# First head pairs started from split loads and products of ones; value products of a head pair gathered into two column-group runs

## The diff under test

The step list is rewritten for every batch but the last. Before, a pair's value product of chunk jc stood behind score chunk jc+1, so four runs of column-group products lay between the score chunks. Now the previous pair's last two value products and its row sums stand behind score chunk 0, and this pair's first two behind chunk 2; the first maximum stands behind chunk 1, the next two behind chunk 2, the last behind the value products. The step that spreads the reciprocals over rows (rzb) is a step of its own.

In the opening x is loaded first, wmod and the weights in parts. Two modulation columns are made before the first pair and six later, the first layernorm's application moves from ScalarE to VectorE, the gate step behind the first score chunk, the second V half and the next projection between and behind the maxima. Products of ones, 16 before the first columns for 11, and 6, 4 and 4 more, stand where TensorE would wait.

```diff
-WARM = 11
+WARM, WARM_VE, WARM_RSTD, WARM_HT = 16, 6, 4, 4
...
+    def pair(k, p):
+        maxima, turned = ahead(k, p)
+        prev = (k, p - 1) if p else (k - 1, PAIRS - 1)
+        def beside(spot):
+            if k:
+                for s in {(1, "sc0"): [("out0",), ("ln", 1)], (1, "max1"): [("lnb", 1)], (2, "sc0"): [("ht", 1)],
+                          (2, "max3"): [("count",)],
+                          (3, "sc0"): [("full",)] if k == EARLY else []}.get((p, spot), ()):
+                    add(k - 1, *s)
+            for s in {(0, "sc0"): [("load",)], (1, "end"): [("ln", 0)], (2, "sc0"): [("scb",)],
+                      (2, "max1"): [("lnb", 0)], (2, "pv"): [("ht", 0)], (3, "max3"): [("gates",)],
+                      (3, "end"): [("xp",)]}.get((p, spot), ()):
+                add(k + 1, *s)
+        add(k, "sc0", p, 0)
+        beside("sc0")
+        if k == p == 0:
+            add(0, "gates")
+            add(0, "xp")
+        if k == 0 and p in (1, 2):
+            add(0, "init", 2 + p)
+        if prev[0] >= 0:
+            add(prev[0], "pv0", prev[1], 2)
+            add(prev[0], "pv0", prev[1], 3)
+            add(prev[0], "z0", prev[1])
+        if 0 < PAIRS * k + p <= E1:
+            add(k, "expert", PAIRS * k + p - 1)
+        add(k, "sc0", p, 1)
+        add(k, "sum0", p, 1)
+        steps.append(maxima[0])
+        beside("max1")
+        add(k, "sc0", p, 2)
+        add(k, "sum0", p, 2)
+        steps.extend(maxima[1:3])
+        if p == 0 and k:
+            add(k, "v0", 0)
+            add(k, "v0", 1)
+        beside("max3")
+        add(k, "pv0", p, 0)
+        add(k, "pv0", p, 1)
+        steps.append(maxima[3])
+        if prev[0] >= 0:
+            add(prev[0], "zt", prev[1])
+        beside("pv")
+        add(k, "sc0", p, 3)
+        add(k, "sum0", p, 3)
+        steps.append(turned)
+        if prev[0] >= 0:
+            add(prev[0], "rzb", prev[1])
+            add(prev[0], "rz0", prev[1])
+        project(k, p)
+        beside("end")
...
-    for s in (("load",), ("init", 0), ("ln", 0), ("lnb", 0), ("init", 1), ("ht", 0), ("scb",),
-              ("proj0", 0), ("v0", 0), ("v0", 1), ("gates",), ("xp",)):
+    for s in (("load",), ("init", 0), ("ln", 0), ("init", 1), ("lnb", 0), ("init", 5), ("ht", 0), ("scb",),
+              ("init", 7), ("proj0", 0), ("v0", 0), ("max0", 0, 0), ("init", 6), ("max0", 0, 1), ("v0", 1),
+              ("max0", 0, 2), ("max0", 0, 3), ("proj0", 1), ("init", 2)):
         add(0, *s)
-    for i in range(4):
-        add(0, "max0", 0, i)
-    add(0, "proj0", 1)
-    add(0, "init", 2)
     add(0, "mt0", 0)
     for k in range(total):
         for p in range(PAIRS):
+            if k < last:
+                pair(k, p)
+                continue
             maxima, turned = ahead(k, p)
             prev = (k, p - 1) if p else (k - 1, PAIRS - 1)
             for jc in range(NC):
                 add(k, "sc0", p, jc)
                 if jc:
                     add(k, "sum0", p, jc)
-                elif prev[0] >= 0:
+                else:
+                    if p == 0:
+                        add(prev[0], "pv0", prev[1], NC - 2)
                     add(prev[0], "pv0", prev[1], NC - 1)
-                if p == jc == 0 and k:
+                if p == jc == 0:
                     add(k, "v0", 0)
                     add(k, "v0", 1)
                 if jc:
                     add(k, "pv0", p, jc - 1)
-                if k == 0 and (p, jc) in ((1, 0), (2, 0)):
-                    add(0, "init", 2 + p)
-                if jc == 1 and prev[0] >= 0:
+                if jc == 1:
                     add(prev[0], "z0", prev[1])
-                if jc == 1 and 0 < PAIRS * k + p <= E1:
-                    add(k, "expert", PAIRS * k + p - 1)
                 if jc in (1, 2):
                     n = len(maxima) // 2
                     steps.extend(maxima[n * (jc - 1):n * jc])
                 if jc == 3:
                     steps.append(turned)
-                    if prev[0] >= 0:
-                        add(prev[0], "zt", prev[1])
+                    add(prev[0], "zt", prev[1])
+                    add(prev[0], "rzb", prev[1])
                     project(k, p)
-                if k:
-                    after0(k - 1, (p, jc))
-                if k < last:
-                    before0(k + 1, (p, jc))
-                else:
-                    before1(first, (p, jc))
-            if prev[0] >= 0:
-                add(prev[0], "rz0", prev[1])
+                after0(k - 1, (p, jc))
+                before1(first, (p, jc))
+            add(prev[0], "rz0", prev[1])
...
+            sp.dma_start(xin[:, :, :], xv[0]).then_inc(x_in.sem, 16)
             sp.dma_start(craw, cT).then_inc(s_c, 16)
-            sp.dma_start(xin[:, :, :], xv[0]).then_inc(x_in.sem, 16)
-            for l in range(2):
-                sp.dma_start(rawm.rearrange("p (l k) d -> p l k d", l=2)[:, :, 2 * l:2 * l + 2, :],
-                             wmod[:, :, 3 * l:3 * l + 2, :]).then_inc(s_mod, 16)
-            sp.dma_start(raw0, wqkv0).then_inc(s_wq, 16)
+            sp.dma_start(rawm[:, 0:2, :], wmod[:, 0, 0:2, :]).then_inc(s_mod0, 16)
+            for q, landed in zip(w0_parts, s_wq):
+                sp.dma_start(raw0[:, q], wqkv0[:, q]).then_inc(landed, 16)
+            sp.dma_start(rawm[:, 4:6, :], wmod[:, 1, 0:2, :]).then_inc(s_mod, 16)
+            sp.dma_start(rawm.rearrange("p (l k) d -> p l k d", l=2)[:, :, 2:4, :],
+                         wmod[:, :, 3:5, :]).then_inc(s_mod, 16)
...
-                if n == 1:
-                    act.wait_ge(s_wq, 16)
-                    for q in w0_parts:
-                        act.activation(w0[:, 0, q], raw0[:, q], COPY).then_inc(s_whi, 1)
+                for part in {1: (0, 1), 5: (2,)}.get(n, ()):
+                    act.wait_ge(s_wq[part], 16)
+                    q = w0_parts[part]
+                    act.activation(w0[:, 0, q], raw0[:, q], COPY).then_inc(s_whi, 1)
+                if n == 6:
+                    act.wait_ge(s_pm, 2)
+                    mp = O[:, 0:6 * B].rearrange("p (k b) -> p k b", k=6)
+                    act.activation(modc[:, 2::2, :], mp[:, 0::2, :], COPY).then_inc(s_modc, 1)
+                    act.activation(modc[:, 3::2, :], mp[:, 1::2, :], ID, bias=1.0).then_inc(s_modc, 1)
...
-            def zt_step(ph, p):
+            def rzb_step(ph, p):
...
-                    mp = side[:, 0, 0:8 * B].rearrange("p (k b) -> p k b", k=8)
-                    dve.tensor_copy(modc[:, 0::2, :], mp[:, 0::2, :]).then_inc(s_modc, 1)
-                    dve.tensor_scalar(modc[:, 1::2, :], mp[:, 1::2, :], 1.0, None, ALU.add).then_inc(s_modc, 1)
-                    for done, q in enumerate(w0_parts, 1):
-                        dve.wait_ge(s_whi, done)
-                        dve.tensor_tensor(w0[:, 1, q], raw0[:, q], as32(w0[:, 0, q]), ALU.subtract).then_inc(s_w0, 1)
+                    mp = side[:, 0, 0:2 * B].rearrange("p (k b) -> p k b", k=2)
+                    dve.tensor_copy(modc[:, 0, :], mp[:, 0, :]).then_inc(s_modc, 1)
+                    dve.tensor_scalar(modc[:, 1, :], mp[:, 1, :], 1.0, None, ALU.add).then_inc(s_modc, 1)
+                for part in {1: (0,), 5: (1, 2)}.get(n, ()):
+                    q = w0_parts[part]
+                    dve.wait_ge(s_whi, part + 1)
+                    dve.tensor_tensor(w0[:, 1, q], raw0[:, q], as32(w0[:, 0, q]), ALU.subtract).then_inc(s_w0, 1)
...
+            def lnb(ph, n):
+                if ph.k or n:
+                    return
+                dve.wait_ge(rstd_up[0].sem, rstd_up[0].at(ph.path, 0))
+                for c in range(NC):
+                    i = dve.tensor_scalar(nrm[:, c, :], xin[:, c, :], rstd[:, c:c + 1], shift[:, c:c + 1],
+                                          ALU.mult, ALU.add)
+                i.then_inc(nrm_up[0].sem, 1)
...
-            for _ in range(WARM):
-                mm(O[:, 0:P], ones[:, :], ones[:, :])
+            def busy(n):
+                for _ in range(n):
+                    mm(O[:, 0:P], ones[:, :], ones[:, :])
+            busy(WARM)
             pe.wait_ge(s_silu, 2)
-            pe.wait_ge(s_mod, 32)
-            mp = side[:, 0, 0:8 * B].rearrange("p (k b) -> p k b", k=8)
-            for k in range(8):
-                i = mm(mp[:, k, :], rawm[:, k, :], sT[:, k // 4, :])
+            pe.wait_ge(s_mod0, 16)
+            mp = side[:, 0, 0:2 * B].rearrange("p (k b) -> p k b", k=2)
+            for k in range(2):
+                i = mm(mp[:, k, :], rawm[:, k, :], sT[:, 0, :])
             i.then_inc(s_pm, 1)
+            pe.wait_ge(ve_up[0].sem, 1)
+            busy(WARM_VE)
+            pe.wait_ge(rstd_up[0].sem, 1)
+            busy(WARM_RSTD)
...
+            def init(ph, n):
+                if n == 7:
+                    busy(WARM_HT)
+                if n == 6:
+                    pe.wait_ge(s_mod, 32)
+                    for k in range(6):
```

(30 more changed lines are left out.)

## The program it belongs to

```python
mod = (silu(L0_c) @ L0_wmod).reshape(16, 6, 1, -1)
sa, ca, ga, sb, cb, gb = (mod[:, i] for i in range(6))
ga, gb = (sign(g) * maximum(abs(g), 0.25) for g in (ga, gb))
h = layernorm(x) * (1 + ca) + sa               # x: 16 batches x 512 x 128
x = x + ga * attn0(h, Wq, Wk, Wv, Wout, bout)  # 8 heads of 64, softmax over 512
h = layernorm(x) * (1 + cb) + sb
x = x + gb * ffn0(h, ...)                      # 8 experts, 100 places each, filled in batch order
# layer 1: the same frame, attention of 16 heads of 8 with a relative bias added
# after the softmax and a layernorm behind it, then a mixture of 8 experts (silu(g) * u)
```

## The kernel as it stood

| what | value |
|---|---|
| median of 3 runs | 592.99 us (590.55 to 593.39) |
| the profiled execution | 592.99 us, span of the slowest core 591.2 us |
| the cores' spans | 584.6 to 591.2 us |
| TensorE busy | 555.2 us (94%), 3164 matmuls |
| VectorE, ScalarE, GpSimd busy | 377.1 (64%), 337.3 (57%), 268.8 us (45%) |
| TensorE busy and granted clock, 0 to 15 us | 9.41 us, 0.79 |
| the same, 20 to 30 us | 7.48 us, 0.79 |
| the same, 90 to 150 us | 59.51 us, 1.00 |

### Its profile

One profiled execution on the slowest core, in us unless ns is written; L12 is line 12 of the kernel. 1 busy time (PEld: TensorE's weight loads), 2 busy tenths in 40 slices (PEclk: granted clock), 3 DMA queues, 4 the chain that ended last, 5 costly groups with the idle time before them and its releaser, 6 DMA issues.

```text
span 591.2 us, 8732 instructions; the slowest of 8 cores (584.6 to 591.2 us)
## 1 busy us (share of the span) xinstructions
PE 555.2 (94%) x3164; PEld 349.5 (59%) x3164; DVE 377.1 (64%) x684; ACT 337.3 (57%) x508; POOL 268.8 (45%) x223
## 2 busy tenths in 40 slices
PE   6799999999999999899989999999999997999997
PEld 5554546545554456444455445447667775888886
DVE  3547756786578746858676765894743357666556
ACT  3445764675467555455556456767466655556563
POOL 3145644565455644465222012405334445566664
PEclk7789999999999999989999799999999998999999
DMA  7205760000000000000000000000000000000000
GB/s 175 77 1 132 228 177 1 1 0 19 1 1 1 1 1 0 2 0 2 1 1 1 2 0 1 2 0 1 1 1 1 2 1 0 1 19 1 1 1 23
DMA packets 11168, 13.03 MB, mean 22 GB/s; under 512 B 1360, under 2 KB 8944, under 8 KB 11120
## 3 DMA queue, kind: packets, MB, share of 16 engines
q1 hardware_dynamic: 11120, 12.41, 7.6%
HBM read 11.86 MB, written 0.55 MB: 21 GB/s over the span
## 4 chain that ended last, share of the span: by engine, by line
PE 63%; DVE 18%; issue 8%; ACT 6%; POOL 2%; DMA 1%; SPq 0%; POOLq 0%; DVEq 0%; ACTq 0%
PE ring L1377 37%; PE O L1377 13%; PE Y L1377 9%; DVE nm L1213 3%; DVE nm L1086 3%; ACT nrm L850 2%; PE Y L1473 2%; DVE st L1058 1%; POOL rstd L742 1%; DMA Pt<-wmod 1%; DVE th L1288 1%; ACT th L979 1%; DVE acc L1347 1%; PE ring L1647 1%; POOL hs L810 1%
## 5 line engine op out<-in xcount | busy, mean ns | idle before, releaser
L810 POOL TENSOR_TENSOR hs<-hs,th 128x512 f32<-128x512 f32 x63 | 93.1, 1480 | 98.4 <-DVE th L1288 98.3
L1377 PE MATMUL O<-Pt,V 128*64 128x512 f32 (+1 forms) x512 | 104.4, 620 | 0.0
L878 ACT ACTIVATE Pt<-ring 128x1024 f32<-128x1024 f32 x64 | 65.4, 1022 | 59.6 <-PE ring L1377 58.2
L1377 PE MATMUL ring<-hT,w 128*128 128x512 f32 (+1 forms) x336 | 93.6, 415 | 2.3 <-ACT hT L843 1.0
L1288 DVE SCALAR_TENSOR_TENSOR th<-th,ring 128x512 f32<-128x512 f32 x64 | 44.0, 687 | 77.5 <-ACT th L979 77.1
L1086 DVE TENSOR_REDUCE nm<-ring 128x2 f32<-128x1024 f32 x64 | 75.2, 1220 | 26.9 <-PE ring L1377 26.7
L941 ACT ACTIVATE Pt<-ring 128x1024 f32<-128x1024 f32 x64 | 65.1, 1024 | 42.2 <-PE ring L1377 42.0
L1213 DVE TENSOR_REDUCE nm<-ring 128x2 f32<-128x1024 f32 x64 | 76.1, 1220 | 19.6 <-PE ring L1377 19.3
L1377 PE MATMUL ring<-qk 64*128 64x512 f32 x512 | 83.6, 436 | 4.4 <-DVE nm L1086 2.1
L756 POOL TENSOR_TENSOR PS<-PS,Pt 128x1024 f32<-128x1024 f32 x32 | 76.5, 2389 | 16.3 <-ACT Pt L878 15.6
L1377 PEld LDWEIGHTS ring<-qk 64*128 64x128 f32 x512 | 44.3, 189 | 51.8 <-issue 24.3
(11 more groups left out here) (203 smaller groups left out, 749.5 us busy)
## 6 DMA issues: line engine op xcount, KB each, us to landing
wgu<-wgu SPq DMA_DIRECT2D x8, 512.0 KB, 11.4
wd<-wd SPq DMA_DIRECT2D x8, 256.0 KB, 11.1
biasd<-tabx SPq DMA_DIRECT2D x1, 2048.0 KB, 13.7
xin<-x SPq DMA_DIRECT2D x4, 256.0 KB, 3.5
Pt<-wqkv SPq DMA_DIRECT2D x1, 768.0 KB, 8.5
Pt<-wmod SPq DMA_DIRECT2D x2, 256.0 KB, 6.3
out<-acc SPq DMA_DIRECT2D x4, 128.0 KB, 2.1
wgate<-wmod SPq DMA_DIRECT2D x2, 128.0 KB, 8.3
```

What stands on the lines that cost most here:

```text
L810: pool.tensor_tensor(hs[:, turn(ph, n), :], hs[:, turn(ph, n), :], th[:, n % 2, :], ALU.mult).then_inc(hs_up.sem, 1)
L878: act.activation(Pt[:, jc, :, :], unit(ph, "sc0", p, jc)[:, :, :], EXP, scale=SCALE0).then_inc(p0_up.sem, 1)
L1377: return pe.matmul(o, lhsT, rhs, start=start, stop=stop, **k)
```

## Expected

TensorE was taken to bound the kernel where the change acts, with real waits only in the opening. About 8 us from the opening and 5 us from 12 pairs, together 13 us, gave 580.5 us, range 574 to 587.

## On the chip

The changed kernel takes 597.23 us against 592.91 us, medians of ten executions each: by these 4.3 us slower, where 580.5 us was forecast. The profiled execution took 596.12 us, and its cores' spans are 589.7 to 594.4 us. TensorE is busy for 553.1 us of the slowest core's span (555.2 before), VectorE for 388.0 us (377.1 before).

What follows compares the result with a forecast made beforehand.

Steps and rivals of the forecast that it cites:

- The opening: Before the first scores: earlier first projection plus work moved beside or behind the first maxima, about 8 us gained in sum.
- The half before the first projection: Start of kernel: one early 128 KB load, two mod columns, normalisation on VectorE; first projection 3 to 4 us sooner.
- The half from there to the first scores: First maxima: gates, second V half and projection 1 go beside or behind them, worth another 3 to 4 us.
- The granted clock: In the opening: products of ones may bring the high clock sooner; no size given.
- Turns between row and column groups: Head pairs: two of four column-group runs vanish, 2 x (0.26 + 0.05) = 0.6 us gained a pair.
- The wait for the maxima: Head pairs: the transpose waits on VectorE's four maxima and ring slots run short; 0.2 us a pair given back.
- The strongest way to the other side: Every pair: ring slots unfreed, transpose waits 1.2 us more, 14 us; with lower later clock 597 us; slower 0.03.

## Review

### Why the prediction was wrong

The forecast was 580.5 us, faster by 13 us; measured were 597.23 us, some 4 us slower than before (ratio 1.0068 [1.0044, 1.0092]).

**Main cause.** The new order puts the step that counts how the experts fill and the step that makes the gates on VectorE in front of the last of the four maxima, and the operations in them that read two SBUF operands run while GpSimd sums exponentials, so that they last until the sum ends (0.19 us becomes 1.68). TensorE then waits at the transpose of the maxima and at the next projection: 10.4 + 3.1 us between 30 and 250 us against 1.8 us before, on one core, at full clock up to 210 us in both traces. With those two steps moved behind the last maximum, and nothing else changed, the kernel took 588.65 us, some 8 us less. With GpSimd's sums shortened to an eighth of their columns and the order left as changed it took 588.15 us; that also shortens GpSimd's own work, so it doesn't price the stretching exactly.

**The opening, forecast at 8 us.** Right in direction, too large in size: two halves of 3 to 4 us each were added up at their upper ends. With the new opening and the old pairs the kernel took 586.98 us, 5.8 us under the kernel before. The half before the first projection gave 2.9 us between the slowest cores of the two traces (12.78 for 15.72 us), but 1.3 us on core 4 (11.95 for 13.27). The half from there to the first scores gave 1.9 us on the slowest cores (13.8 us before, 11.9 after): the maxima were spread, not pulled together, as VectorE waited 0.30 and 0.80 us for products behind the six late columns and the second V half. The granted clock went from 0.79 to 1.00 in the first 15 us, which the forecast named only as a possibility.

**Turns between row and column groups, forecast at 0.6 us a pair.** This term was sized too large. TensorE's busy time over the twelve pairs fell by 2.0 us (168.4 to 166.4), 0.2 us a pair. The price of a turn into and out of a run of score products, 0.26 us, was taken from runs of eight and of twelve products, on the belief that a longer run costs only its products; by it 22 products in a row would take 2.68 us. With VectorE's maxima taken over half of the columns, so that TensorE hardly waited for them, this run took 2.98 us, and a plain pair came out 0.3 us shorter with the new order, 12.0 for 12.3 us. Inside the long run a weight load waited 0.40 us for a slot that ScalarE freed late, so the price of the turn may have been right and its gain lost to this wait; no run separates the two.

**The wait for the maxima, forecast at 0.2 us a pair.** This is the step that failed. In the plainer pairs the wait is 0.49 us where it was at most 0.3 before, so the estimate was fair there, and with the 0.3 us of the turns it is a draw: 12.8 us for the second pair's interval in both kernels. What the estimate left out is that VectorE has the count step in two of the twelve pairs and the gates step in three, whose places in the list had moved too: they had stood behind all four maxima and came to stand before the last. There the waits are 1.2 to 1.8 us, with 3.1 us more, in two waits, at the projections behind the count pairs. So the waits grew by 11.7 us in sum, where 0.2 us in each of twelve pairs makes 2.4. The prediction treated all twelve pairs as the plain one, and counted of VectorE's work only the maxima.

**The strongest way to the other side** was named: the transpose of the maxima waits some 1.2 us more per pair and the time is 597 us. The place was right and the chance of 3% far too small, but the 597 us are met in part by luck. The waits there grew by 8.6 us and not by 14, the granted clock over the whole span was not lower but higher (0.986 to 0.997 on the cores, 0.968 to 0.988 before), and the turns gave less than forecast. The reason given, ring slots freed late, was not the main one.

**The sum.** Over the twelve reordered pairs, on one core at full clock, the time goes from 172.9 to 181.4 us: TensorE stands still for 10.5 us more (15.1 for 4.6) and is busy for 2.0 us less. With the new opening alone the kernel gained 5.8 us; the new order behind it cost some 10 us, and that leaves the 4 us.

**What stays open.** With count and gates behind the last maximum the pairs still cost 1.7 us against the old ones (588.65 for 586.98 us). Moving the two steps gained some 8 us, and the pairs' intervals on one core show 5.6 of them; the rest goes with the spread between cores, the slowest of which has the lower granted clock, and why is not known. The share of the granted clock in the opening's 5.8 us wasn't isolated either.

### What to carry to other kernels

When a schedule is reordered for TensorE, write out each other engine's queue too, in every variant of the repeated block: VectorE took its steps in the order of the list, and a small step in front of the one that TensorE waits for can cost its full length plus whatever stretches it. Ask of each moved VectorE operation with two SBUF inputs what GpSimd does at that moment. And when a price comes from short runs, check for a longer one whether the slots that it writes come free in time.

### What the runs showed of the hardware

VectorE operations with two SBUF inputs were stretched to the end of a running GpSimd sum: 0.19 us to 1.68, 0.69 us to 2.34, 0.69 us to 1.19; operations with at most one SBUF input were not (two maxima from PSUM in 2.36 us, 0.69 us for a gates operation with one input in PSUM, 0.71 us for a transpose, each under a sum). With products of ones in each opening wait the granted clock was 1.00 over the first 30 us on all eight cores, where it had been 0.74 to 0.83 before; no run has the other changes of the opening without these products.
